# Transposing V for four heads at once in an early-fusion kernel

## The chip, the core and the metric

The kernel runs on one core of a Trainium2 chip. The metric is the device time of one execution in microseconds; lower is better. Three runs of the kernel before gave 5780.77, 5788.44 and 5793.42 us, median 5788.44.

## The reference

Sixty-four images are computed. Each image becomes 143 patch tokens and a class token, 128 text tokens are put behind them, and the 272 tokens of 128 values pass through a self-attention block of eight heads with 16 values each, a mixture of eight experts with the two best chosen, a second attention with a running memory across images, and a last layer with one of sixteen experts. Only the first attention matters here:

```python
h = jnp.concatenate([_L0_tok_ref(x, W, b, cls_token, pos_emb), txt], axis=1)   # 64 x 272 x 128
# _L0_attn_ref, on the normalised h
Q, K, V = x @ Wq.T + bq, x @ Wk.T + bk, x @ Wv.T + bv
Q, K, V = (a.reshape(B * H, L, dh) for a in (Q, K, V))                         # no transpose: 34 tokens make a head
attn = jax.nn.softmax(jnp.einsum('bqd,bkd->bqk', Q, K) * dh ** -0.5, axis=-1)
context = jnp.einsum('bqk,bkd->bqd', attn, V).reshape(B, L, D)
```

The reshape takes heads from rows of the token matrix: a head is 34 tokens of 128 values, read as 272 rows of 16.

## The kernel before, in words

The program has three stages, one after the other: `images` (patches, first attention, experts, features for the memory), `memory` and `experts_out`. The change lies in `images`, which is a loop over rounds. Round i works on the attention of image i, on the end of the attention of image i - 1 and the beginning of that of image i + 1 (the lists `first`), on the experts of image i - 2, and on the features of images i - 3 and i - 4. Each engine has its own program, written out by hand in its own order, and the engines meet at semaphores; an engine stops at a wait, and all that stands behind it in its program waits too.

A round on PE (the function `Round` of the tensor block) begins with waits for v, for h2 of image i - 3, which closes the round before on DVE, and for the maximum of head 0. Then PE computes the scores of head 1 (`scores`, L508), transposes V (L578) and waits for VectorE's copy of it. After that come the eight heads: scores of head h + 2, one step of the list `first`, `maxima` (L559, a transpose that brings the row maxima to SBUF by way of ACT), `shifted` (L523, the scores transposed and less the maximum, for ACT's exponentials), and another step of `first`. Steps 0 to 6 of `first` are the product with wo (L433), the mean of the layer norm (L397), the variance (L404) and the spread of the inverse deviation (L413). Behind the heads come eight experts: two products up (L542), two down (L549), and a broadcast of the gate (L612), with the steps of the list `second` between them. `values` (L534) multiplies the exponentials with V, for heads 0 to 3 within the heads and for heads 4 to 7 at the experts' beginning.

V of an image is stored to memory by SyncE (L307), read back as `vd` with head, row and token in other places (L319), and lies there as 17 partitions: row 0 holds ones, which give the softmax's sums, rows 1 to 16 the values; the columns are head by head, 272 each. PE transposes each head in three pieces of 91, 91 and 90 columns into bank 5 of PSUM, 24 transposes in all, and VectorE copies the 408 columns into `vaug` in one instruction (L1035). In VectorE's program that copy stands behind the end of the round before (h2 at L1064, a reciprocal at L955, and the product of the denominators, `divide`, at L961) and ahead of the maximum of head 1 (L1025), which in turn releases PE's scores of head 2.

Bank 4 holds the contexts of four heads, and the broadcast gates among the experts. Bank 5 holds the maxima's rows among the heads, and the experts' sum among the experts.

SyncE issues every transfer of the round in one order: images and text to come, contexts of heads 0 to 3, v and the parts of q and k, contexts of heads 4 to 7, then `load_heads` (v, a wait for the stored q and k, and six loads of them), the softmax's sums (`den`) and the contexts (`cfm`), the features and h2.

Of the kernel before, what the change touches and what calls it, by code (L numbers as in the profile page):

```python
# [24 lines left out]
L = LX + TXT  # L25
KC = 768 // 128
H = 8
DH = D // H
# [8 lines left out]
RT = -(-L // 3)  # L37
# [16 lines left out]
CTX_ROWS = 3 * 32 + DH + 1  # L54
# [32 lines left out]
def images(nc, x, txt, tok_w, pos, vecs, wqkv, wo, wr, br, w1, w2, b2, wp, ident, tri, expert_rows, h2_d, feat_d):  # L87
# [7 lines left out]
    with ctx:  # L95
# [49 lines left out]
        ks = sb("ks", [ROWS, 2, H, L], bf16)  # L145
        vd = sb("vd", [DH + 1, H, L])
        vaug = sb("vaug", [RT, H, 3, DH + 1])
# [63 lines left out]
        v_in = sem("v_in")  # L211
# [81 lines left out]
        def _(sp):  # L293
# [22 lines left out]
            def load_heads(b, f):  # L316

                sp.wait_ge(v_stored, (b + 1) * 16)
                sp.dma_start(vd[1:DH + 1, :, :].rearrange("d h (j t) -> d h j t", j=H),  # L319
                             v_d.rearrange("(j d) (h t) -> d h j t", j=H, h=H)).then_inc(v_in, 16)  # L320
                sp.wait_ge(qk_stored, (b + 1) * 16 * H)
                for row, part, n in GROUPS:
                    rows = slice(row, row + n * DH)
                    sp.dma_start(qs[rows, f, :, :], qk_d[:, 0, part, :, :].unsqueeze(1).to_broadcast([DH, n, H, L]))\
                      .then_inc(qk_in, 16)
                    sp.dma_start(ks[rows, f, :, :], qk_d[:, 1, 0:n, :, :]).then_inc(qk_in, 16)
# [53 lines left out]
            load_x(0)  # L380
            load_text(0)
            sp.wait_ge(tok_mm, 1)
            load_x(1)
# [9 lines left out]
        def _(pe):  # L393
# [133 lines left out]
            def values(b, c):  # L527

                pe.wait_ge(probs, b * H + 4 * c + 4)
                if c:  # L530
                    pe.wait_ge(ctx_out, b * 2 + 1)
                for t, (k0, nk) in enumerate(KT):
                    for g in range(4):
                        last = mm(P[32 * g:32 * g + DH + 1, 4, 0:L], vaug[0:nk, 4 * c + g, t, :],  # L534
                                  pT[0:nk, 4 * c + g, t, :], start=(t == 0), stop=(t == 2), tile_position=(0, 32 * g))
                last.then_inc(pv_mm, 1)
# [26 lines left out]
            class Round:  # L563
                eng = pe

                def __call__(self, i, p):
                    heads, experts = there(i), there(i - 2)
                    if heads:
                        pe.wait_ge(v_in, (i + 1) * 16)
                        if known(i, 3):  # L570
                            pe.wait_ge(h2_ready, i - 2)
                        pe.wait_ge(max_ready, i * H + 1)
                        scores(i, 1, p)

                        for h in range(H):
                            for t, (k0, nk) in enumerate(KT):
                                c = (h * 3 + t) * (DH + 1)
                                last = nc.tensor.transpose(P[0:nk, 5, c:c + DH + 1], vd[:, h, k0:k0 + nk],  # L578
                                                           ident_s[0:DH + 1, 0:DH + 1])
                        last.then_inc(v_tr, 1)  # L580
                        pe.wait_ge(vaug_ready, i + 1)
                        maxima(i, 0)
# [311 lines left out]
        def _(dve):  # L894
# [133 lines left out]
            class Round:  # L1028
                eng = dve

                def __call__(self, i, p):
                    heads, experts = there(i), there(i - 2)
                    if heads:
                        dve.wait_ge(v_tr, i + 1)
                        V.tensor_copy(vaug[:, :, :, :], P[0:RT, 5, 0:H * 3 * (DH + 1)].rearrange(  # L1035
                            "p (h t d) -> p h t d", h=H, t=3)).then_inc(vaug_ready, 1)
                        maximum(i, 1)
# [35 lines left out]
            V.memset(ks[BLOCKS:ROWS, :, :, :], 1.0).then_inc(consts_set, 1)  # L1073
            V.memset(vd[0:1, :, :], 1.0).then_inc(consts_set, 1)
            V.memset(P[:, :, :], 0.0).then_inc(consts_set, 1)
# [805 lines left out]
```

## Time and profile before

| | before |
|---|---|
| runs, median (lowest to highest) | 5788.44 us (5780.77 to 5793.42) |
| the profiled execution, its device time | 5792.87 us |
| its span, first to last instruction | 5791.1 us |
| PE busy | 4818.0 us, 83% |
| DVE / ACT / POOL busy | 2837.8 / 2413.3 / 1761.3 us |
| mean granted clock of TensorE | 0.753 of 2.4 GHz |
| DMA, mean | 58 GB/s |

The busy shares are those of the whole span. The matmuls' ends are modelled, so the start of one instruction to the start of the next on the same engine says more than an instruction's own length where they follow each other without a gap. The clock is granted at one of two levels, 1.2 GHz (shown as 0.50) and 2.4 GHz (1.00); a stretch that holds both shows a mean. The first two thirds of the span are the 64 rounds, the rest the memory stage and the last experts.

### The profile page before, as it was taken

What the parts mean: (1) busy time and instruction counts of PE and PEld (TensorE: products, weight loads), DVE (VectorE), ACT (ScalarE), POOL (GpSimd) and SP (SyncE); (2) the same over time, 40 slices, a digit from 0 to 9 for tenths busy, and PEclk for the clock granted to TensorE, in tenths of its full rate; (3) what the DMA queues carried; (4) which work ended last, traced back from release to release, by engine and by line L of the source; (5) the groups of instructions that cost most, each with busy time, mean ns of one, the idle gap of its engine ahead of it and who ended that gap; (6) DMA issues with size and microseconds to landing.
All of it is one profiled execution on the core that took longest, in us unless ns stands there. A gap on an engine that the chain in (4) does not pass through costs nothing. (4 is left out here: it accounts for less than half of the span.)

```text
span 5791.1 us, 137105 instructions
## 1 busy us (share of the span) xinstructions
PE 4818.0 (83%) x51650; PEld 3683.6 (64%) x51650; DVE 2837.8 (49%) x5053; ACT 2413.3 (42%) x4906; POOL 1761.3 (30%) x3442
## 2 busy tenths in 40 slices
PE   4788888888888888888888888888688898899666
PEld 3566666666666666666666666665477787788555
DVE  2344444444444444444444444444376666666455
ACT  1344444444444444444444444444333333332333
POOL 1234333333333333333333333333322111111000
PEclk8788887887887888888788788887655555555666
DMA  4433443443443443453354354342322222221221
GB/s 61 49 55 52 58 64 49 55 68 49 55 66 52 54 65 54 53 63 57 51 59 63 50 58 65 49 56 49 81 57 68 66 61 61 61 61 29 74 65 59
DMA packets 721021, 336.29 MB, mean 58 GB/s; under 512 B 567260, under 2 KB 660532, under 8 KB 720332
## 3 DMA queue, kind: packets, MB, share of 16 engines
q1 hardware_dynamic: 720716, 331.74, 37.2%
q8 instruction: 251, 4.11, 0.3%
q14 instruction: 54, 0.44, 0.0%
HBM read 197.34 MB, written 134.25 MB: 57 GB/s over the span
## 5 line engine op out<-in xcount | busy, mean ns | idle before, releaser
L1049 DVE TENSOR_TENSOR hs<-gl,P 128x544 f32<-128x544 f32 x512 | 368.6, 720 | 1036.0 <-ACT gl L853 696.0
L1025 DVE TENSOR_REDUCE nmx<-P 91x3 f32<-91x816 f32 x512 | 512.9, 1002 | 629.7 <-PE P L508 416.8
L542 PE MATMUL P<-x,w_s 128*128 128x272 f32 x2048 | 599.3, 417 | 13.5 <-ACT gl L853 13.5
L549 PE MATMUL P<-hs,w_s 128*128 128x272 f32 x2048 | 559.9, 396 | 56.3 <-DVE hs L1049 56.3
L853 ACT ACTIVATE gl<-P,vec_s 128x272 f32<-128x272 f32 x1024 | 436.7, 487 | 268.7 <-PE P L542 265.2
L846 ACT ACTIVATE qs<-P 3x272 bf16<-3x272 f32 x512 | 197.2, 385 | 797.0 <-PE P L559 792.4
L871 ACT ACTIVATE pT<-P 91x816 f32<-91x816 f32 x512 | 433.7, 847 | 145.4 <-PE P L523 140.1
L508 PE MATMUL P<-ks,qs 96*91 96x136 bf16 (+1 forms) x3072 | 392.3, 287 | 120.3 <-DMA ks<-qk_d 57.0
L542 PEld LDWEIGHTS P<-x,w_s 128*128 128x128 f32 x2048 | 377.1, 196 | 173.8 <-issue 65.2
L523 PE MATMUL P<-qs,ks 99*91 99x136 bf16 (+1 forms) x3072 | 378.6, 279 | 111.6 <-ACT pT L871 109.8
L549 PEld LDWEIGHTS P<-hs,w_s 128*128 128x128 f32 x2048 | 379.6, 190 | 142.3 <-DVE hs L1049 70.0
L733 POOL TENSOR_TENSOR rstd<-sd,mhalf_s 91x6 f32<-91x6 f32 (+1 forms) x132 | 170.9, 1295 | 921.1 <-ACT sd L781 921.1
L508 PEld LDWEIGHTS P<-ks,qs 96*91 96x91 bf16 (+1 forms) x3072 | 326.9, 171 | 175.3 <-issue 58.5
L1474 POOL TENSOR_TENSOR gram<-gram,mask_s 128x512 f32<-128x512 f32 x136 | 181.5, 1334 | 831.8 <-ACT gram L1399 831.8
L523 PEld LDWEIGHTS P<-qs,ks 99*91 99x91 bf16 (+1 forms) x3072 | 283.1, 159 | 183.8 <-issue 95.3
L559 PE MATMUL P<-ident_h,nparts 91*3 91x91 bf16 (+1 forms) x1536 | 180.6, 242 | 251.0 <-POOL nparts L665 199.3
L1533 DVE TENSOR_TENSOR inv<-inv,tmp 128x62 f32<-128x62 f32 (+15 forms) x527 | 349.1, 662 | 18.6 <-DVE tmp L1531 0.7
L559 PEld LDWEIGHTS P<-ident_h,nparts 91*3 91x3 bf16 (+1 forms) x1536 | 84.0, 90 | 404.6 <-POOL nparts L665 223.9
L1531 DVE TENSOR_TENSOR tmp<-low,inv 128x62 f32<-128x62 f32 (+15 forms) x527 | 325.2, 617 | 29.1 <-issue 10.0
L645 POOL TENSOR_TENSOR nparts<-nmx,ones_s 91x3 bf16<-91x3 f32 x512 | 99.9, 195 | 757.4 <-DVE nmx L1025 693.5
L413 PE MATMUL P<-diag,ones_s 91*128 91x91 f32 x1536 | 282.6, 354 | 34.5 <-DVE diag L910 34.5
L413 PEld LDWEIGHTS P<-diag,ones_s 91*128 91x128 f32 x1536 | 263.5, 263 | 47.3 <-DVE diag L910 47.0
(200 smaller groups left out, 9111.8 us busy)
## 6 DMA issues: line engine op xcount, KB each, us to landing
kin<-feat_d SPq DMA_DIRECT2D x68, 768.0 KB, 8.8
feat_d<-feat SPq DMA_DIRECT2D x128, 318.5 KB
xb<-in_x SPq DMA_DIRECT2D x64, 429.0 KB, 3.3
qk_d<-parts SPq DMA_DIRECT2D x512, 51.0 KB, 6.8
feat_d<-feat SPq DMA_DIRECT2D x64, 315.0 KB
qs<-qk_d SPq DMA_DIRECT2D x64, 204.0 KB, 3.8
ks<-qk_d SPq DMA_DIRECT2D x64, 204.0 KB, 4.2
rd<-read_d SPq DMA_DIRECT2D x192, 45.5 KB
```

Of the source, the lines that this page charges most:

```text
L413: last = mm(P[:, 6 + half, s:s + RT], ones_s[0:RT, :], diag[:, half, t, :], start=True, stop=True)
L508: last = mm(P[0:nk, a, t * HALF:(t + 1) * HALF], qs[0:BLOCKS, f, h, k0:k0 + nk], ks[0:BLOCKS, f, h, a * HALF:(a + 1) * HALF], start=True, ...
L523: last = mm(P[0:nk, 2 + a, t * HALF:(t + 1) * HALF], ks[:, f, h, k0:k0 + nk], qs[:, f, h, a * HALF:(a + 1) * HALF], start=True, stop=True)
L542: last = mm(P[:, 2 * (e % 2) + k, 0:L], w1_s[:, e, k * D:(k + 1) * D], x2[:, p, :], start=True, stop=True)
L549: last = mm(P[:, 5, 0:L], w2_s[:, e, k, :], hs[:, e % 2, k, :], start=False, stop=(e == E1 - 1 and k == 1))
L559: last = mm(P[0:PARTS, 5, k0:k0 + nk], nparts[0:nk, h % 2, t, :], ident_h[0:nk, 0:nk], start=True, stop=True)
L853: A(gl[:, e % 2, k, :], P[:, 2 * (e % 2) + k, 0:L], ACT.Gelu, bias=vec(f"b1_{2 * e + k}")).then_inc(gelu_done, 1)
L871: A(pT[:, h, :, :].rearrange("p t (a c) -> p a t c", a=2), P[0:RT, 2:4, 0:3 * HALF].rearrange("p a (t c) -> p a t c", t=3), ACT.Exp, scale ...
L1025: V.tensor_reduce(nmx[:, h % 2, :], P[0:RT, 0:2, 0:3 * HALF].rearrange("p a (t c) -> p t a c", t=3), AX.XY, ALU.max, negate=True).then_inc ...
L1049: V.tensor_tensor(hs[:, e % 2, :, :], gl[:, e % 2, :, :], P[:, 4, 0:L].unsqueeze(1).to_broadcast([128, 2, L]), ALU.mult)\
L1531: chain.link(V.tensor_tensor(step, low[:, below, :, s:s + 1].to_broadcast(shape), inv[:, s:s + 1, :, 0:s + 1].to_broadcast(shape), ALU.mult))
L1533: chain.link(V.tensor_tensor(inv[:, below, :, 0:s + 1], inv[:, below, :, 0:s + 1], step, ALU.add))
```

## The change

Four heads stand under each other in SBUF: `vd` has 113 partitions in place of 17, head g of a group of four at partitions 32g + 1 to 32g + 16, and a row of ones ahead of each, so that one transpose of 113 partitions by 91 columns turns four heads. There are two groups of four and three pieces of columns, six transposes in all, the first three into bank 5 and the other three into bank 4. VectorE copies each bank by itself as soon as it is filled, leaving out the partitions between the heads, which after the transpose are columns. The load of v becomes four transfers, one for each place in the group. PE's wait ahead of the maxima is for the first copy, and the wait for the second moves to the first use of V, at head 5. The whole of `vd` is set to one at the beginning, in place of its first row, and SyncE waits for that.

```diff
-        vd = sb("vd", [DH + 1, H, L])
+        vd = sb("vd", [CTX_ROWS, 2, L])
@@ load_heads (SyncE)
-                sp.dma_start(vd[1:DH + 1, :, :].rearrange("d h (j t) -> d h j t", j=H),
-                             v_d.rearrange("(j d) (h t) -> d h j t", j=H, h=H)).then_inc(v_in, 16)
+                src = v_d.rearrange("(j d) (c g t) -> g d c j t", j=H, c=2, g=4)
+                for g in range(4):
+                    sp.dma_start(vd[32 * g + 1:32 * g + DH + 1, :, :].rearrange("d c (j t) -> d c j t", j=H), src[g])\
+                      .then_inc(v_in, 16)
@@ start of SyncE's program
             load_text(0)
+            sp.wait_ge(consts_set, NSET)
             sp.wait_ge(tok_mm, 1)
@@ values (PE)
                 if c:
                     pe.wait_ge(ctx_out, b * 2 + 1)
+                else:
+                    pe.wait_ge(vaug_ready, b * 2 + 2)
@@ Round (PE)
-                        pe.wait_ge(v_in, (i + 1) * 16)
+                        pe.wait_ge(v_in, (i + 1) * 16 * 4)
...
-                        for h in range(H):
+                        for c in range(2):
                             for t, (k0, nk) in enumerate(KT):
-                                c = (h * 3 + t) * (DH + 1)
-                                last = nc.tensor.transpose(P[0:nk, 5, c:c + DH + 1], vd[:, h, k0:k0 + nk],
-                                                           ident_s[0:DH + 1, 0:DH + 1])
-                        last.then_inc(v_tr, 1)
-                        pe.wait_ge(vaug_ready, i + 1)
+                                last = nc.tensor.transpose(P[0:nk, 5 - c, 128 * t:128 * t + CTX_ROWS], vd[:, c, k0:k0 + nk],
+                                                           ident_s[0:CTX_ROWS, 0:CTX_ROWS])
+                            last.then_inc(v_tr, 1)
+                        pe.wait_ge(vaug_ready, i * 2 + 1)
                         maxima(i, 0)
@@ Round (DVE)
-                        dve.wait_ge(v_tr, i + 1)
-                        V.tensor_copy(vaug[:, :, :, :], P[0:RT, 5, 0:H * 3 * (DH + 1)].rearrange(
-                            "p (h t d) -> p h t d", h=H, t=3)).then_inc(vaug_ready, 1)
+                        for c in range(2):
+                            dve.wait_ge(v_tr, i * 2 + c + 1)
+                            V.tensor_copy(vaug[:, 4 * c:4 * c + 4, :, :], P[0:RT, 5 - c, 0:384].rearrange(
+                                "p (t g x) -> p g t x", t=3, g=4)[:, :, :, 0:DH + 1]).then_inc(vaug_ready, 1)
                         maximum(i, 1)
@@ start of DVE's program
-            V.memset(vd[0:1, :, :], 1.0).then_inc(consts_set, 1)
+            V.memset(vd[:, :, :], 1.0).then_inc(consts_set, 1)
```

## Rows read from the trace of the kernel before

**Rows 1.** The page: busy time of each engine, and slices of the span.

```profile
PE 4818.0 (83%) x51650; PEld 3683.6 (64%) x51650; DVE 2837.8 (49%) x5053; ACT 2413.3 (42%) x4906; POOL 1761.3 (30%) x3442
...
PEclk8788887887887888888788788887655555555666
```

**Rows 2.** Busy time in six rounds: us, PE, PEld, DVE, ACT, POOL, clock, DMA.

```profile
1669.08:1735.22 66.14, 58.29 (x361) 41.20 (x359) 28.86 (x52) 29.13 (x60) 23.95 (x51) 0.77 0.41 54
1735.22:1797.89 62.67, 54.21 (x361) 38.67 (x359) 28.90 (x52) 28.96 (x60) 23.92 (x51) 0.84 0.43 57
1797.89:1859.82 61.93, 53.22 (x360) 38.12 (x358) 28.78 (x52) 28.96 (x60) 23.96 (x51) 0.83 0.43 58
1859.82:1921.53 61.71, 52.89 (x360) 38.24 (x358) 28.90 (x52) 28.96 (x60) 23.91 (x51) 0.83 0.45 58
1921.53:1982.99 61.46, 52.75 (x361) 38.24 (x359) 28.78 (x52) 28.96 (x60) 23.96 (x51) 0.83 0.43 58
1982.99:2044.55 61.56, 52.75 (x360) 38.24 (x359) 28.91 (x52) 28.95 (x60) 23.92 (x51) 0.83 0.43 58
```

**Rows 3.** Timeline, start of a round: start, us, engine, line, operation, idle before, releaser.

```profile
1667.92 0.44 DVE L1064 TENSOR_TENSOR h<-h,P 128x272 f32<-128x272 f32 x1 [0.24 <-PE P L549]
...
1669.08 2.29 PE L578 MATMUL P<-ident_s,vd 17*91 17x17 f32 x24
...
1669.30 0.44 DVE L961 TENSOR_TENSOR cfm<-cfm,den 128x272 f32<-128x272 f32 x1
...
1671.42 0.58 DVE L1035 COPY vaug<-P 91x408 f32<-91x408 f32 x1 [1.67 <-PE P L578]
1671.92 0.99 DVE L1025 TENSOR_REDUCE nmx<-P 91x3 f32<-91x816 f32 x1
...
1672.13 0.39 PE L559 MATMUL P<-ident_h,nparts 91*3 91x91 bf16 x3 [0.75 <-DVE vaug L1035]
...
1672.96 0.91 PE L508 MATMUL P<-ks,qs 96*91 96x136 bf16 x6 [0.45 <-DVE nmx L1025]
```

**Rows 4.** Timeline of PE in the next round.

```profile
1735.22 1.82 PE L578 MATMUL P<-ident_s,vd 17*91 17x17 f32 x24
...
1738.62 0.91 PE L508 MATMUL P<-ks,qs 96*91 96x136 bf16 x6 [0.55 <-DVE nmx L1025]
...
1750.21 0.39 PE L559 MATMUL P<-ident_h,nparts 91*3 91x91 bf16 x3 [3.12 <-POOL nparts L665]
```

**Rows 5.** Prices: bursts of transposes with their clock, and a strided copy (minimum, median, maximum).

```profile
4501.52:4502.99 1.47, 1.47 (x14) 1.14 (x7) 0.79 (x4) 1.25 (x2) 0.12 (x1) 0.50 0.06 11
5442.97:5443.97 1.00, 1.00 (x13) 1.00 (x13) 0.00 (x0) 0.51 (x2) 0.00 (x0) 1.00 0.00 0
...
L1539 DVE COPY invT<-P x34: 1011/1015/1049, 4242.7 to 5345.1; 128x512 f32<-128x512 f32 x34
```

**Rows 6.** Busy time before and behind the clock's fall in three rounds; one late stretch.

```profile
1670.40:1680.30 9.90, 8.70 (x53) 6.36 (x53) 4.91 (x8) 3.89 (x7) 1.91 (x9) 0.50 0.15 48
1735.30:1738.30 3.00, 2.02 (x27) 1.77 (x27) 1.88 (x4) 0.19 (x1) 0.00 (x0) 1.00 0.60 182
1738.60:1745.20 6.60, 6.58 (x36) 4.62 (x37) 3.39 (x6) 2.82 (x4) 1.91 (x9) 0.50 0.01 3
...
1921.60:1922.70 1.10, 1.10 (x18) 1.10 (x18) 0.56 (x2) 0.00 (x0) 0.00 (x0) 1.00 0.63 155
1922.90:1929.40 6.50, 5.30 (x34) 4.01 (x34) 3.32 (x6) 2.48 (x5) 1.92 (x9) 0.50 0.19 69
...
1700.90:1711.10 10.20, 10.20 (x42) 5.24 (x41) 2.08 (x4) 4.11 (x8) 0.89 (x1) 0.50 0.92 38
```

**Rows 7.** SyncE's issues of v and q in a round; landing of v, all rounds.

```profile
2026.25 0.61 SPq L319 DMA_DIRECT2D vd<-v_d  x1
...
2030.89 0.56 SPq L324 DMA_DIRECT2D qs<-qk_d  x1
...
DMA to landing us min/median/max: 5.4/6.2/8.4
```

## The prediction

> **What bounds the kernel now.** I read the page's busy shares and slices first, then six rounds of the image stage, then the start of two of those rounds instruction by instruction, then the prices, then the queue of SyncE. PE is the busiest engine by far, 83% of the span, and nothing else is over 49% [rows 1]. The slices show the stage in which the change lies: some two thirds of the span at a granted clock that moves between 0.7 and 0.8, ahead of two stages that the change doesn't touch [rows 1]. That stage is 64 rounds. Six of them in a row, cut at the first V transpose of each, take 66.14, 62.67, 61.93, 61.71, 61.46 and 61.56 us [rows 2], 375.47 in all and 62.58 in the mean. The reader is to see two things there: DVE, ACT and POOL have less than half of a round each, and the one round of 66.14 has a lower clock, 0.77 against 0.83 or 0.84, and more PE time, 58.29 against 52.75, for the same work.
>
> A busy PE isn't a full one, so I look at the start of a round. In the round that begins at 1669 us PE runs the second head's scores, then the 24 transposes from 1669.08; DVE can copy them only at 1671.42, and its maximum of the second head's scores stands behind that copy and starts at 1671.92; PE's next scores (1672.96) wait for that maximum [rows 3]. Between the transposes and those scores PE has only one small burst, 0.39 us. So from the first transpose to the third head's scores there are 3.88 us, and each of them is on the path: transposes, copy, maximum, scores. The round of 1735 us has the same order and needs 3.40 us, from 1735.22 to 1738.62, as its transposes take 1.82 rather than 2.29 [rows 4]. What follows is in order on PE behind those scores: the product with wo, which starts the layer norm's chain, and at the end of that chain PE stands 3.12 us for POOL [rows 4]. That wait hides nothing of a gain, since its chain begins behind the scores too. The end of the round is PE's run through eight experts.
>
> **The change part by part.**
> *Transposes.* 24 small ones (17 columns moving) go, 1.82 to 2.29 us. Six with 113 columns moving come. No row has this shape. From below, the transposes of the last stage (91 columns moving) come 12 in 1.00 us at granted clock 1.00, start of the burst to start of the next line (whose first product is the thirteenth in the row's count), 0.083 each [rows 5]; scaled by 113/91 that is 0.10 each and 0.62 for six (an estimate). From above, those of the memory stage (128 columns) come six in 1.47 us at clock 0.50, cut in the same way (the row's count takes in the tails of their neighbours), 0.245 each [rows 5]. At the start of a round the clock is 1.00 for the first microsecond and more [rows 6], so I take 0.10: 0.31 us for the first three, 0.62 for six.
>
> *Copy.* One copy of 408 columns (0.58 us recorded, the maximum 0.50 behind its start [rows 3]) becomes two of 204, each from its own bank. DVE operations that read PSUM take 0.44 us at 272 columns [rows 3] and the copy 0.58 at 408: some 0.001 us for a column, so 0.37 for 204, and 0.29 from start to start with the same overlap. The source is now strided; the strided copy of the memory stage takes 1.015 us for 512 columns [rows 5], which makes 0.40 for 204 and is the upper bound.
>
> *What is late next.* Ahead of the copy DVE still has the reciprocal and the product of the denominators, which end at 1669.30 + 0.44, 0.66 us after the first transpose [rows 3]; with the overlap seen there the first copy can start at 0.60. The first three transposes are done at 0.31, and from the last transpose's start to the copy I allow the 0.3 us that lie between (24 transposes in 2.29 recorded, 2.34 to the copy). So PE and DVE are ready together, at 0.60. Second copy at 0.90 (transposes done 0.62 + 0.3 = 0.92), maximum at 1.21, and 1.04 later (1671.92 to 1672.96) the scores, at 2.25. Against 3.88 and 3.40 that is a gain of 1.63 and 1.15, 1.39 in the mean, and 64 rounds make 89 us. With the transposes at 0.245 the second copy starts at 1.77, the scores at 3.10, the gain is 0.78 and 0.30, and 64 rounds make 35. With strided copies at 0.40 each the gain is 0.2 less, 13 us over all rounds. Neither bound reaches below zero.
>
> *The load of v.* One transfer of 136 KB becomes four of 34 KB, the same runs of 34 values. SP issues it at 2026.25 in 0.61 us and then stands until 2030.89 for the stores of q and k [rows 7]; four issues of up to 0.64 end at 2028.8, so the wait covers them with 2 us to spare. Were it gone, six loads of q and k, then the loads of the denominators and contexts, would come 1.9 us later; and nothing says that DVE, which takes the denominators only at the round's end, would have to wait for them. Landing takes 5.4 to 8.4 us [rows 7], and v is wanted 18 us after issue. Cost nothing.
>
> *Waits and the rest.* PE's wait ahead of the first maxima now needs only the first copy, more than a microsecond sooner. The wait ahead of the first context (head 5) is for a copy that ended long before: nothing. Bank 4, used by the second three, was last read by the experts' products, which PE's wait for h2 at the top of the round already covers: nothing. The memset and SP's wait for constants come once, ahead of a first round that waits for loads: nothing.
>
> *What the clock does with 89 us.* The rounds aren't equal because the granted clock isn't. It falls to 0.50 shortly after the transposes: between 3.1 and 3.4 us into the round of 62.67, and between 1.2 and 1.4 into that of 61.46 [rows 6]; the rounds between them in length come between them in time too [rows 2]. So here a later fall goes with a longer round. A round that gets shorter brings the next one's transposes earlier against the fall; the fall then comes later into the round, and the round gets longer again. In the rounds of 61.46 and 61.56 the fall hardly moves any more, and next to it the sequence breaks: in the round that begins at 1669, where the fall comes before 1.3, there is another half-speed stretch from 31.8 us on, among the experts, 10.2 us of PE without a gap [rows 6], and the round takes 66.14, which is 4.58 more than 61.56. I expect that shorter rounds settle just where the fall keeps its place, at 61.46, and stay short of the break. The first eight rounds get the whole 1.39, 11 us; the other 56 go from 62.58 to 61.46, 1.12 each, 63 us. Sum 74.
>
> The profiled execution took 5792.9 us around its span of 5791.1, 4.4 above the median of the runs, 5788.4. Against its own time the sum gives 5719, against the median 5714; I say 5715.
>
> **The rivals.**
> A, the forecast: rounds of 61.46, 5700 to 5735. Chance 0.42.
> B, the clock gives more. All of the path's gain is 5700. If the half-speed stretch after the transposes goes in some rounds, as there is less idle time ahead of it, more: 10.2 busy us at half speed cost 4.58, so 0.45 each, and the 6.58 busy us of one such stretch [rows 6] cost up to 3.0; in a third of the rounds that is 60 us, 5640. For it: PE stands idle less where the clock falls. Against: about a microsecond of idleness stays. Chance 0.25.
> C, the break stays: one round in six at 66.14, the others at 61.46, mean 62.24, 0.34 less for 56 rounds and 11 for the first, 30 us, 5758. For it: it has recurred with a period of six. Chance 0.14.
> D, the six large transposes take nearly as long as the 24: at 0.245 each, 35 us, 5753. Against it stands the burst at 0.083 at full clock. Chance 0.05. The Trainium skill has a rule on this, in TensorE: Matmul & The Clock Gate, Part 4: PE-mode transpose. It puts a 128x128 transpose in bf16 at about 275 ns inside a kernel and says that transposes don't count as activity for the clock. By the first, six would take 1.65 us (an estimate) and the path would gain 23 us, 5765; the burst of the last stage, 0.083, disagrees. By the second, the fall after the transposes would stay where it is and B would lose its larger half; no row here separates it, since the clock falls after small transposes that hardly stream anything.
> E, slower: the rounds settle where the extra stretch among the experts comes often. Its place is the stretch from 31.8 us on, its price 4.58 us a round. With the others at 61.46 it decides from 1.12/4.58, one round in four; in every second one the mean is 63.75, 1.17 more than now, 66 less the 11 of the first rounds: 5843. For it: the settling point lies next to the break. Chance 0.10.
> F, no difference: the gain of the path is lost at a later wait, for instance on the layer norm's chain. Against it, that chain starts behind the same scores. Chance 0.04.
>
> **How the numbers follow.** A measurement tells about 0.2% from no change, so under 5777 is faster and over 5800 slower. A to D, 0.86, are faster, less 0.01 for their ends: 0.85; F and that end 0.05; E 0.10. The range takes in A, C, D and most of B, from 5650 to 5778, and leaves out E, F and the lower end of B.
>
> **What would show it.** Right: in the profile after, six transposes in about 0.6 us, two copies of about 0.37 on DVE right behind the product of the denominators, and 2.2 to 2.4 us from the first transpose to the third head's scores; rounds of 61.4 to 61.5 with one and the same fall of the clock and no extra stretch among the experts. Wrong in the path: over 3 us to the scores. Wrong in the clock: rounds whose mean isn't near 61.46 though the path is 1.2 to 1.6 shorter; under it is B, over it C or E. SP's row for qs would show the load of v uncovered if it came directly behind the fourth issue.

## The result and the profile after

The changed kernel takes 5699.76 us (median of 4 runs, 5694.42 to 5701.67); the kernel before took 5788.59 beside it. The ratio is 0.9846, with a 95% interval of 0.9829 to 0.9863: 88.8 us faster. The forecast was 5715 with a range of 5650 to 5778, and faster with a chance of 0.85. The sign and the range held, and the rounds came out as in rival A, the likeliest case; the time itself lies 0.2 us below A's 5700 to 5735, at the 5700 that rival B gave for the whole gain of the path. But these 89 us are not the 89 that the path was thought to bring. What follows shows that the clock took back a part of them, and that the first eight rounds and the stages behind the rounds came out shorter than they were put at.

The profiled execution of after took 5694.42 us, 1.8 of them outside its span, so it lies 5.3 below the median of the runs. Its page, the busy time of each engine, answers [rows 1]:

```profile
PE 4734.2 (83%) x50498; PEld 3589.3 (63%) x50498; DVE 2838.8 (50%) x5117; ACT 2412.2 (42%) x4906; POOL 1767.3 (31%) x3442
```

Nothing has changed places: PE still has 83%, and it lost 84 busy us. The granted clock of the image stage is read better from the rows below than from the slices of [rows 1], where a digit 7 or 8 takes in all from 0.7 to 0.9: in rounds 8 to 62 it is 0.82 before and 0.83 after. To see where the span got shorter I cut both executions at three instructions: the first V transpose of round 0, that of round 8, that of the last round (round 63), and the end. The columns are those of [rows 2]. First before, then after:

```profile
59.09:542.69 483.60, 379.48 (x2616) 276.55 (x2615) 194.56 (x344) 197.28 (x399) 153.46 (x372) 0.80 0.42 50
542.69:3982.60 3439.91, 2968.21 (x19680) 2131.04 (x19679) 1586.26 (x2806) 1594.12 (x3300) 1316.52 (x2805) 0.82 0.43 57
3982.60:5791.10 1808.50, 1455.10 (x29303) 1264.39 (x29301) 1042.97 (x1885) 618.14 (x1200) 285.01 (x253) 0.60 0.25 60
```

```profile
60.50:525.30 464.80, 357.52 (x2474) 258.16 (x2473) 194.84 (x352) 197.16 (x399) 153.53 (x372) 0.81 0.43 52
525.30:3903.64 3378.34, 2906.25 (x18692) 2053.67 (x18689) 1585.72 (x2861) 1593.11 (x3300) 1316.78 (x2805) 0.83 0.45 58
3903.64:5692.60 1788.96, 1455.38 (x29286) 1265.79 (x29283) 1045.54 (x1886) 618.18 (x1200) 290.68 (x253) 0.60 0.25 61
```

The loads ahead of round 0 take 1.4 us more, the first eight rounds 18.8 less, the following 55 rounds 61.6 less, and from the last round's transposes to the end it is 19.5 less: 98.5 in all. The last of these holds, besides the last rounds, only stages that the change doesn't touch, with the same busy time on PE.

The start of two rounds, for [rows 3]:

```profile
1999.78 0.77 PE L582 MATMUL P<-ident_s,vd 113*91 113x113 f32 x6
2000.10 0.44 DVE L965 TENSOR_TENSOR cfm<-cfm,den 128x272 f32<-128x272 f32 x1
2000.46 0.64 DVE L1040 COPY vaug<-P 91x204 f32<-91x204 f32 x2
...
2001.02 0.99 DVE L1029 TENSOR_REDUCE nmx<-P 91x3 f32<-91x816 f32 x1
2002.06 0.80 PE L511 MATMUL P<-ks,qs 96*91 96x136 bf16 x5 [0.83 <-DVE nmx L1029]
...
2061.06 0.77 PE L582 MATMUL P<-ident_s,vd 113*91 113x113 f32 x6
2061.48 0.44 DVE L965 TENSOR_TENSOR cfm<-cfm,den 128x272 f32<-128x272 f32 x1
...
2063.61 0.69 PE L511 MATMUL P<-ks,qs 96*91 96x136 bf16 x4 [0.83 <-DVE nmx L1029]
```

The path is the one that was forecast, nearly to the hundredth: six transposes (0.77 to the end of the last, 0.101 from the start of one to the start of the next), two copies of 0.64 together, 0.56 from the first one's start to that of the maximum, and 2.28 us from the first transpose to the third head's scores. Every second round needs 2.56: there DVE's product of the denominators ends 0.86 into the round in place of 0.76, and the first copy starts 0.07 behind that end and not 0.08 ahead of it, with the branch of the loop, which holds two rounds, between them in DVE's program. The mean, 2.42, is 1.22 less than the 3.64 of the two rounds of [rows 3, 4].

From round 8 on all rounds are like these two, and I call them settled; the columns are those of [rows 2]:

```profile
1999.78:2061.06 61.28, 52.92 (x344) 37.42 (x342) 28.74 (x53) 28.96 (x60) 23.96 (x51) 0.83 0.45 58
2061.06:2122.66 61.60, 52.80 (x343) 37.30 (x341) 28.96 (x53) 28.96 (x60) 23.94 (x51) 0.83 0.44 58
```

The mean of the two is 61.44, against 62.58 in [rows 2]; over all 55 rounds it is 61.42 against 62.54. The round of 66.14 has gone, and the second stretch among the experts [rows 6] with it: nine of the 55 rounds had it before, none has it after. PE is busy for 52.9 us in a round, as before (52.75), though 24 transposes of some 2 us became six of 0.77. So something else got longer. Lay a round of before of nearly the same length, the one at 1921.53 in [rows 2], beside the one at 1999.78. PE's timeline, first before, then after:

```profile
1921.54 2.19 PE L578 MATMUL P<-ident_s,vd 17*91 17x17 f32 x24
...
1925.31 0.91 PE L508 MATMUL P<-ks,qs 96*91 96x136 bf16 x6 [0.45 <-DVE nmx L1025]
...
1928.87 1.06 PE L397 MATMUL P<-h,mean_w 128*128 128x272 f32 x2
...
1930.31 0.29 PE L559 MATMUL P<-ident_h,nparts 91*3 91x91 bf16 x3
...
1946.41 1.69 PE L534 MATMUL P<-pT,vaug 91*17 91x272 f32 x24
1947.93 0.29 PE L559 MATMUL P<-ident_h,nparts 91*3 91x91 bf16 x3
```

```profile
2005.61 1.22 PE L400 MATMUL P<-h,mean_w 128*128 128x272 f32 x2
...
2007.66 0.39 PE L564 MATMUL P<-ident_h,nparts 91*3 91x91 bf16 x3
...
2023.76 2.49 PE L539 MATMUL P<-pT,vaug 91*17 91x272 f32 x24
2026.08 0.29 PE L564 MATMUL P<-ident_h,nparts 91*3 91x91 bf16 x3
```

After is 1.49 us ahead at the scores (2.28 against 3.77 into the round) and still 1.5 at the products with mean_w (5.83 against 7.34). These take 1.44 us before, from the start of the line to the next, and 2.05 after: 0.61 is gone. The first contexts take 1.52 before and 2.32 after: 0.80 more is gone, and of 1.49 there is 0.08 left. Both are the last instructions that a half-speed stretch catches, and after it catches more of them. The granted clock (third number from the end) over the products with mean_w and over the contexts before, and over the contexts after:

```profile
1928.87:1930.30 1.43, 1.43 (x6) 0.93 (x4) 1.00 (x1) 1.25 (x2) 0.16 (x1) 0.73 0.00 0
1946.40:1947.90 1.50, 1.50 (x25) 0.67 (x25) 1.00 (x1) 0.00 (x0) 0.20 (x1) 0.90 0.00 0
...
2023.76:2026.00 2.24, 2.24 (x25) 0.94 (x25) 1.00 (x1) 0.00 (x0) 0.72 (x4) 0.57 0.00 0
```

After, the products with mean_w lie wholly at half speed, inside the stretch of the next row. PE's clock and busy time in the first of these stretches, in after, which answers the round of 61.46 in [rows 6]:

```profile
2002.00:2008.40 6.40, 6.34 (x34) 4.38 (x35) 3.17 (x7) 2.83 (x4) 1.91 (x9) 0.50 0.14 52
```

Before, the fall came 1.2 us into the round, and part of that half-speed stretch lay on PE's wait for the copy and the maximum, where half speed costs nothing: 5.30 us busy of 6.50. After, the fall comes at 2.2, when that wait is nearly over, and the stretch of the same length lies on work: 6.34 busy of 6.40. That is how the clock takes back what the path gives.

SyncE in the same round of after, for [rows 7]:

```profile
2041.36 2.57 SPq L321 DMA_DIRECT2D vd<-v_d  x4
2047.65 0.55 SPq L326 DMA_DIRECT2D qs<-qk_d  x1
```

The four issues end at 2043.93 and the loads of q and k wait until 2047.65: the wait covers them with 3.7 us to spare.

### The profile page after: what moved, and what is told of

Read it like the earlier page. It is cut to its first block and busy times, and to the rows that moved or that the text cites. A ratio compares the mean times of both kernels' runs of the same rounds, so it can differ in the third digit from the quotient of the medians.

```text
span 5692.6 us, 135290 instructions
## 1 busy us (share of the span) xinstructions
PE 4734.2 (83%) x50498; PEld 3589.3 (63%) x50498; DVE 2838.8 (50%) x5117; ACT 2412.2 (42%) x4906; POOL 1767.3 (31%) x3442
## 5 line engine op out<-in xcount | busy, mean ns | idle before, releaser
L547 PE MATMUL P<-x,w_s 128*128 128x272 f32 x2048 | 581.3, 407 | 15.8 <-ACT gl L857 15.8
```

What stands on the lines that cost most here:

```text
L547: last = mm(P[:, 2 * (e % 2) + k, 0:L], w1_s[:, e, k * D:(k + 1) * D], x2[:, p, :], start=True, stop=True)
```

## The experiments

Twelve kernels, all with the whole computation; the products, transposes and copies that some of them add are not used by anything. The table has each kernel's median, its ratio to the kernel before on the same chip with the 95% interval, and, of its profiled execution, the three stretches of the account above.

| kernel | median us | ratio | rounds 0-7 | rounds 8-62 | rest |
|---|---|---|---|---|---|
| before | 5788.59 | 1 | 483.6 | 3439.9 | 1808.5 |
| after | 5699.76 | 0.9846 [0.9829, 0.9863] | 464.8 | 3378.3 | 1789.0 |
| e1_split_copy | 5729.96 | 0.9889 [0.9872, 0.9905] | 484.8 | 3378.5 | 1805.3 |
| e2_one_copy | 5697.94 | 0.9843 [0.9826, 0.9859] | 465.3 | 3378.5 | 1792.6 |
| e3_late_06 | 5679.73 | 0.9795 [0.9776, 0.9814] | 482.1 | 3347.9 | 1795.3 |
| e4_fill_products | 5591.58 | 0.9654 [0.9638, 0.9671] | 459.4 | 3269.2 | 1801.8 |
| e5_fill_transposes | 5590.40 | 0.964 [0.9622, 0.9658] | 469.3 | 3268.2 | 1794.8 |
| e6_fill_all | 5360.77 | 0.926 [0.9245, 0.9276] | 434.7 | 3064.3 | 1789.1 |
| e7_before_fill | 5737.72 | 0.9904 [0.9887, 0.992] | 489.0 | 3378.6 | 1808.2 |
| e8_before_fill_all | 5774.44 | 0.9962 [0.9947, 0.9977] | 472.6 | 3430.9 | 1806.3 |
| e9_fill_more | 5328.57 | 0.9191 [0.9176, 0.9207] | 432.2 | 3040.2 | 1797.5 |
| e10_fill_more_late | 5401.01 | 0.9316 [0.9301, 0.9332] | 444.9 | 3108.5 | 1789.1 |
| e11_long_program | 5544.66 | 0.957 [0.9554, 0.9586] | 455.9 | 3222.1 | 1804.5 |
| e12_before_shifted | 5605.08 | 0.9678 [0.9656, 0.97] | 468.0 | 3278.4 | 1797.0 |

### Does the settled round depend on the path? (e1, e2, e3)

**e1_split_copy** is the kernel before with its 24 small transposes, now in two banks with a copy of each (shortened; the two copies and the wait ahead of the first contexts are left out):

```
-    for h in range(H):
+    for c in range(2):
+        for h in range(4): ...      # P[0:nk, 5 - c, o:o + DH + 1]
+        last.then_inc(v_tr, 1)
-    pe.wait_ge(vaug_ready, i + 1)
+    pe.wait_ge(vaug_ready, i * 2 + 1)
```

> The kernel before with one part of the change: the 24 small transposes stay, but the first twelve go to bank 5 and the other twelve to bank 4, and VectorE copies each bank by itself (0.29 us behind the last transpose in place of 0.50). Theory S, settling: any shortening of the start of a round, however small, moves the rounds to where the clock's fall keeps its place, so from the ninth round on they take 61.44 us as they do in the changed kernel, with no further half-speed stretch among the experts: 5788 - 56 x 1.13 - 64 x 0.2 x 8/64 = about 5723. Theory P, the path alone: 0.2 us in each of 64 rounds, 13 us, 5775, with the six-round pattern and its round of 66 still there.

5729.96 us, where theory S had 5723. In the mean of rounds 8 to 62 the scores come 3.58 us after the first transpose, against 3.63 in the kernel before and 2.42 in after, so the path is shorter by 0.05 us in the mean (0.2 are gained only in a few of the first rounds, 3.19 against 3.40). Yet the 55 rounds behind the eighth take what they take in after; the row of the whole stretch:

```profile
544.04:3922.53 3378.49, 2903.90 (x19681) 2104.73 (x19679) 1592.72 (x2861) 1590.69 (x3300) 1312.64 (x2805) 0.83 0.44 58
```

3378.49 against 3378.34, and none of the 55 rounds has the second stretch among the experts. So in the settled rounds the whole change, with 1.2 us of path, brings no more than this does. What it has over e1 in the rounds are the first eight, 464.8 against 484.8.

**e2_one_copy** is after with one copy of 408 columns from both banks, behind all six transposes (shortened):

```
-    for c in range(2):
-        dve.wait_ge(v_tr, i * 2 + c + 1)
-        V.tensor_copy(vaug[:, 4 * c:4 * c + 4, :, :], P[0:RT, 5 - c, ...
+    dve.wait_ge(v_tr, i + 1)
+    V.tensor_copy(vaug..."p (c g) t x -> p c g t x", P[0:RT, 4:6, 0:384]...
```

> The changed kernel with its second half undone: six transposes, but one copy of both banks behind all six, 408 columns in 0.50 us. On the path that is the same to 0.1 us (two copies take 0.56 from the start of the first to the maximum). Both theories: 61.44 us in a settled round and a total within 10 of 5700; if the split into two banks and two copies were what gains, 5720 or more.

5697.94 us, rounds of 61.32 and 61.56, and again 3378.45 for the stretch: two copies in place of one bring nothing that these runs can tell.

**e3_late_06** is after with a longer path, two spare copies between the two real ones:

```
+    for o in range(2 * c):
+        V.tensor_copy(spare[:, o, :, :, :], P[0:RT, 5 - c, 0:384]...)
     V.tensor_copy(vaug[:, 4 * c:4 * c + 4, :, :], P[0:RT, 5 - c, 0:384]...)
```

> The changed kernel with two more copies of the second bank, into a spare tile, ahead of the maximum: some 0.56 us more on the path of each round. Theory S: the rounds stay at 61.44 us in the mean, the fall of the clock only comes earlier or later in them; 5700 to 5706. Theory P: 64 x 0.56 = 36 us more, 5736.

The scores come at 2.83 and 3.10, 0.55 later than in after, and the kernel is *faster*: 5679.73 us, with an interval of the ratio that lies just under that of after. Neither theory had that. (Its profiled execution, 5687.38, is the slowest of its four.) Its rounds follow a cycle of six; four of them in a row:

```profile
665.85:726.44 60.59, 51.53 (x343) 36.40 (x342) 29.31 (x55) 28.95 (x60) 23.95 (x51) 0.86 0.46 59
726.44:788.26 61.82, 52.22 (x344) 37.01 (x342) 29.52 (x55) 28.96 (x60) 23.92 (x51) 0.83 0.42 58
788.26:846.75 58.49, 49.14 (x343) 35.23 (x342) 29.27 (x55) 28.96 (x60) 23.95 (x51) 0.91 0.45 61
846.75:907.64 60.89, 51.30 (x343) 36.30 (x342) 29.51 (x55) 28.96 (x60) 23.92 (x51) 0.86 0.44 59
```

The other two take 61.43 and 62.00. These rounds don't come to rest; the six repeat to the end, with a mean of 60.87. In the third of them the clock stays at 1.00 for the first 11.6 us and falls only behind that, and it takes 58.49. So the settling is real but it isn't a law: 0.55 us more of path put the kernel into another cycle, 0.56 us a round below. That is 30.5 us over the settled stretch; the first eight rounds give 17.3 of it back.

### Why does the clock fall? (e4, e5, e7)

**e4_fill_products** is after with one product ahead of PE's wait for the first copy and one behind the first maxima, so that PE's two gaps in [rows 3] are filled:

```
     last.then_inc(v_tr, 1)
+    mm(P[:, 2, 0:L], mean_w[:, :], wp_s[:, 0:L], start=True, stop=True)
     pe.wait_ge(vaug_ready, i * 2 + 1)
     maxima(i, 0)
+    mm(P[:, 2, 0:L], mean_w[:, :], wp_s[:, 0:L], start=True, stop=True)
```

> The changed kernel with a product of constants (128x128 by 272 columns, 0.5 us, into bank 2, which nobody reads before it is written anew) in each of the two gaps of PE behind the transposes, one ahead of the first maxima and one behind them. If the clock falls there because PE is idle between the transposes and the third head's scores, the half-speed stretch of 6.8 us that follows goes away, rounds come near the 58.2 to 58.5 us that the fifth to seventh round of the changed kernel have without that stretch, and the time is about 5700 - 56 x 3.1 = 5526. If the fall has another reason (theory P): no change, 5700, or up to 30 more where a product delays the maxima.

5591.58 us, 108 less than after, with more work on PE. Two of its rounds, the usual kind and the rarer one, and the first 11.3 us of the former:

```profile
1290.70:1348.99 58.29, 49.91 (x348) 35.59 (x346) 28.93 (x53) 28.89 (x60) 23.86 (x51) 0.91 0.45 61
...
1406.84:1469.41 62.57, 54.39 (x347) 37.66 (x346) 29.01 (x53) 28.98 (x60) 23.86 (x51) 0.84 0.46 57
...
1290.70:1302.00 11.30, 7.44 (x70) 5.29 (x68) 7.51 (x13) 5.26 (x9) 3.92 (x12) 1.00 0.17 57
```

The half-speed stretch directly behind the transposes is gone: in all 55 rounds of after the clock falls within the first 5 us, in none of e4. So behind the six large transposes what brings it are the gaps at the start of the round. The stretch that follows stays; there the clock falls some 11 us into the round, during PE's wait of 3.12 us for POOL [rows 4]. And every fourth to sixth round has one more among the experts, as in the round of 62.57; these keep the time above the 5526 that the first theory gave.

**e5_fill_transposes** has five 128x128 fp32 transposes in each of the two places in place of the product:

```
+    for _ in range(5):
+        nc.tensor.transpose(P[:, 2, 0:128], wp_s[:, 0:128], ident_s[:, :])
```

> As the kernel with products in the gaps, but with five transposes of 128x128 in each gap (0.5 us, into the same bank). If transposes keep the clock up as products do, the same as there: about 5526. If transposes do not count for the clock, as the Trainium skill says (TensorE: Matmul & The Clock Gate, Part 4: PE-mode transpose), the fall stays at 2.0 to 2.2 us into the round, the rounds at 61.44, and the time at 5700.

5590.40 us, the same as with products, and the clock behaves in the same way; the start of a round:

```profile
1180.50:1189.30 8.80, 7.46 (x75) 5.75 (x73) 6.47 (x12) 4.99 (x8) 1.91 (x9) 1.00 0.23 73
```

So five transposes of 128 columns hold the granted clock here as a product of 272 does; again none of the 55 rounds has a fall in its first 5 us. The rule of the Trainium skill that the prediction weighed (TensorE: Matmul & The Clock Gate, Part 4: PE-mode transpose), that transposes don't count as activity for the clock as products do, gave 5700 here; the measurement differs by 109 us and decides, for these fp32 transposes (the page's example is bf16).

**e7_before_fill** is e4's edit on the kernel before, with its 24 small transposes.

> The kernel before with a product of constants in each of the two gaps behind its 24 transposes. If the clock's fall behind the transposes is most of what a round can win there, this comes near the changed kernel with the same two products: 5591 plus the path's 1.2 us in 64 rounds, some 5670. If the change's own gain is a matter of the path alone and the clock does not mind, 5790.

5737.72 us, 68 more than expected. The fill that keeps the clock up behind six large transposes in every round doesn't do it behind 24 small ones: in 28 of the 55 rounds the clock falls within the first 5 us, and in 27 there is a stretch among the experts. Two rounds of its cycle of four, and the stretch of 55 rounds:

```profile
1286.10:1346.24 60.14, 52.48 (x364) 37.27 (x362) 28.75 (x52) 28.96 (x60) 23.96 (x51) 0.89 0.47 60
1346.24:1408.78 62.54, 55.05 (x365) 38.58 (x363) 29.01 (x52) 28.96 (x60) 23.91 (x51) 0.84 0.43 57
...
548.83:3927.43 3378.60, 2963.39 (x19901) 2096.62 (x19899) 1586.52 (x2806) 1592.64 (x3300) 1316.55 (x2805) 0.86 0.45 58
```

The last row is the remarkable one. The rounds differ by 2.4 us, and their sum is again 3378.6. After, e1, e2 and e7 come to the same 61.43 in the mean to within 0.005 us, with paths from 2.4 to 3.9 us and different patterns of clock. What is held is the mean period, then, not the place of the fall in each round as the prediction put it. What holds it, these runs don't show.

### A steady clock: what is the path worth by itself? (e6, e9, e10)

**e6_fill_all** adds products in the other gaps of PE among the heads:

```
+def keep(b, h, place):
+    ...
+    for _ in range({(1, "s"): 1, (2, "m"): 5, (6, "s"): 1, (7, "s"): 2}.get((h, place), 0)):
+        mm(P[:, 4, 0:L], mean_w[:, :], wp_s[:, 0:L], start=True, stop=True)
```

("m" stands ahead of the maxima of the next head, "s" ahead of the shifted scores.)

> The changed kernel with products of constants in all of PE's gaps among the heads: the two behind the transposes, one ahead of the second head's shifted scores, five (2.7 us) while PE waits for the inverse deviation, and three while it waits for the last two heads' exponentials. If gaps of PE are what lowers the clock, the half-speed stretches at 11 to 22 us and at 28 to 38 us into a round go as well, the rounds come to about 54 to 55 us and the time to some 5350 to 5400. If the gaps matter only at the transposes: 5591, as with two gaps filled.

5360.77 us, inside the 5350 to 5400 expected; the 55 rounds take 55.7 in the mean.

**e9_fill_more** does the same with three of 512 columns in the largest gap and one in that of the fifth head (shortened):

```
+short = {(1, "s"): 1, (2, "m"): 1, (6, "s"): 1}
+long = {(2, "m"): 3, (4, "m"): 1, (7, "s"): 1}
```

> The changed kernel with all gaps filled and the fifth head's gap too (1.25 us of PE waiting for the maxima), and with longer products in fewer instructions. One round in three still had a half-speed stretch of 3.4 us behind that gap and took 56.4 to 57.2 us against 54.9 of the others. If the gap is its cause, all rounds come to 54.7 to 55.0 and the time to about 5361 - 64 x 0.8 = 5310; if not, 5360.

5328.57 us, the best of all, 0.9191 of the kernel before, and between the 5310 and the 5360 that were expected with and without that gap as a cause. Four of the 55 rounds still have a half-speed stretch, and the others alternate between some 54.8 and 55.6. One of them:

```profile
1267.36:1321.97 54.61, 51.76 (x363) 34.48 (x362) 28.51 (x53) 28.69 (x60) 24.01 (x51) 1.00 0.48 66
```

The clock is 1.00 all through it; PE does the work of a round and ten unused products in less busy time than after needs for the round alone.

**e10_fill_more_late** is e9 with four spare copies on the path, as in e3; the scores come 1.1 us later (at 3.39 and 3.63 in place of 2.28 and 2.56).

> The same with four more copies of the second bank, into a spare tile, ahead of the maximum: 1.12 us more on the path of each round, here with a clock that doesn't move. Theory P, the path by itself: 64 x 1.12 = 72 us more than the same kernel without them. If the path at the start of a round is hidden by something else even without the clock: under 30 more.

5401.01 us, 72.4 more, and 64 rounds of 1.12 are 72. The agreement is better than the reason. A round with a half-speed stretch, one of the same kind without, and the stretch:

```profile
1184.73:1241.77 57.04, 53.16 (x365) 35.51 (x362) 29.66 (x57) 28.79 (x60) 24.09 (x51) 0.97 0.48 63
1297.96:1353.70 55.74, 51.86 (x363) 34.51 (x362) 29.63 (x57) 28.73 (x60) 24.08 (x51) 1.00 0.48 64
...
1190.05:1193.35 3.30, 3.30 (x14) 2.21 (x13) 1.99 (x4) 2.04 (x2) 0.99 (x5) 0.50 0.00 0
```

The undisturbed rounds of e10 are 55.74 and 56.19, those of e9 mostly 54.8 and 55.6, so of 1.1 us of path some 0.77 reach the round; where the rest is absorbed stays open. The other part of the loss is the clock's: 22 of the 55 rounds have such a stretch, 1.3 us each (57.04 against 55.74 for a round of that kind), against 4 in e9. Even here path and clock don't come apart altogether, but the sign is plain and the size is near the path's.

### The same filling without the change (e8, e11, e12)

**e8_before_fill_all** is e6's edit on the kernel before.

> The kernel before with products in all of PE's gaps among the heads, as many as in the changed kernel with all gaps filled. Where the clock does not fall in either, the difference of the two is the path of the change without the clock: 3.40 less 2.28 to 2.57, so 0.8 to 1.1 us a round and 53 to 72 us in all. If the difference is near zero, something else ends last at the start of a round.

5774.44 us, far off. The rounds alternate, and in every second one PE stands still:

```profile
535.17:602.22 67.05, 56.18 (x382) 39.39 (x380) 29.30 (x53) 29.02 (x60) 24.08 (x51) 0.88 0.44 64
602.22:661.55 59.33, 54.97 (x382) 38.91 (x381) 28.02 (x50) 28.73 (x60) 24.14 (x51) 0.93 0.39 51
...
601.46 0.84 PE L508 MATMUL P<-ks,qs 96*91 96x136 bf16 x6 [7.09 <-issue]
...
q8 instruction: 493, 8.08, 0.6%
```

The 7.09 us end at no event that the profile shows. The queue that carries instructions has 493 packets where the kernel before has 251, and 244 of them lie in rounds 8 to 62, where the kernel before has 6. All 27 stalls behind the first rounds begin within 0.6 us of the start of such a packet and end 1.1 to 1.6 us behind the end of one. So this run says nothing of the path: it has a cost of its own.

**e11_long_program** asks whether the length of the loop is that cost: e6 with three of its products replaced by 24 small transposes, so that PE has as many instructions in two rounds as in e8 (1645 against 1640).

```
-    (2, "m"): 5
+    (2, "m"): 2
+    for _ in range(24 if (h, place) == (2, "m") else 0):
+        nc.tensor.transpose(P[0:RT, 4, 0:DH + 1], wp_s[0:DH + 1, 0:RT], ident_s[...])
```

> The changed kernel with all gaps filled, but three of the five products in the largest gap replaced by 24 small transposes (17 columns), so that PE has as many products and transposes in a round as the kernel before had with all gaps filled, 22 more than the kernel before. There PE stood some 7 us every second round with no releaser in the trace, and the queue of instructions carried 493 packets in place of 251. If the length of PE's program is the cause: the same stalls and packets here, and some 200 us more than the 5361 with products. If it is the single load of v or the single copy of the kernel before: no stalls, 5361 and up to 60 more for weaker filling.

5544.66 us, no such stall and 250 packets: length alone isn't it. The 184 us over e6 are near the 200 that were expected for stalls and yet have another cause, the clock: it falls while the small transposes run, where it stayed up with products in their place. They run from 1231.98 to 1234.15, with no gap of PE ahead of them or behind; a stretch from the last of them on:

```profile
1233.80:1244.50 10.70, 10.67 (x73) 8.94 (x76) 3.49 (x6) 4.67 (x8) 5.57 (x17) 0.52 0.00 0
```

**e12_before_shifted** is e8 with 64 small transposes once ahead of the loop, which moves the loop by 128 of PE's instructions:

```
+for _ in range(64):
+    nc.tensor.transpose(P[0:RT, 2, 0:DH + 1], wp_s[0:DH + 1, 0:RT], ident_s[...])
 start(0, 0)
```

> The kernel before with products in all gaps among the heads, and 64 small transposes (128 instructions of PE) once, ahead of the first scores, where PE waits for q and k anyway; the loop of the rounds then lies elsewhere in PE's program, with the same instructions in it. The changed kernel with more instructions in a round did not stand still, so the length alone is not the cause of the 7 us at every second round. If the place of the loop in the program is: no such stalls, some 250 packets of instructions, and what is left against 5361 is the path of the change at a steady clock, 0.8 to 1.1 us a round, 5414 to 5433. If not: stalls, some 490 packets and about 5774 as before.

5605.08 us: the stalls are gone with 253 packets, 6 of them in rounds 8 to 62, so the same loop has them at one place in the program and not at another. The expected 5414 to 5433 failed, and the start of a round shows why:

```profile
1124.60:1126.00 1.40, 1.40 (x21) 1.40 (x21) 0.61 (x2) 0.00 (x0) 0.00 (x0) 0.98 0.63 151
1126.00:1134.00 8.00, 8.00 (x39) 5.64 (x39) 4.04 (x6) 3.20 (x5) 1.90 (x9) 0.50 0.15 54
```

The clock falls during the 24 small transposes, and the next 8 us, in which PE has no gap, go at half speed. It falls within the first 5 us in 38 of the 55 rounds, and in none of e6. With the same filling the change is therefore worth 5605 less 5361, 244 us. How much of it is path can only be bounded: the scores come 4.25 us after the first transpose in the mean of e12 and 2.42 in e6, and 64 times 1.83 would be 117; but where the clock holds in e12 they come at 3.41, and 64 times 0.99 are 63. The rest is in the main the clock, which stays up behind the large transposes and falls with the small ones.

## Why the prediction was right, and where it was right by luck

**Durations: right.** Transposes at 0.10 each were taken from the burst of the last stage [rows 5] and not from the one at 0.245; copies at 0.29 from start to start; third head's scores at 2.25. Measured: 0.101 from start to start, 0.28, 2.28. What was missed is the second kind of round, 2.56, where the copies start 0.27 later; the gain is 1.22 in the mean rather than 1.39.

**SyncE's four issues at nothing: right**, with 3.7 us to spare in place of 2.

**The clock settles the rounds at 61.46: right for this change, for a reason only half understood.** 55 rounds came to 61.42 in the mean, and 61.6 us less than before where 63 was forecast for 56. The break, the round of 66.14 in every six, stayed away, so rivals C and E fell. That the settled period doesn't follow the path is shown by e1 and e7, and the two places where 1.41 of 1.49 us are given back stand in the timeline: a half-speed stretch that used to lie on an idle wait now lies on work. But the prediction said that the fall keeps its place in the round; e7 shows that the mean period is held while the falls move about, and e3 that a kernel can as well drop into another cycle. Which cycle a given path falls into stays open; nothing in the trace of before would have told that 0.55 us more are better than none.

**First eight rounds: mis-sized, 18.8 in place of 11.** The path's 1.39 was taken for each of eight. But rounds 0 and 1 gave 6.9 us and rounds 4 to 6 gave 9.7. In after rounds 4 to 6 had no half-speed stretch directly behind the transposes, and round 1 none before 9.8 us, while before it was there. Round 6 of after and 7 us near its start, then the half-speed stretch of the same round before, from 1.5 us after its first transpose on:

```profile
406.61:464.77 58.16, 48.89 (x343) 35.14 (x342) 28.71 (x53) 28.91 (x60) 23.96 (x51) 0.91 0.45 63
...
409.00:416.00 7.00, 5.14 (x54) 3.94 (x54) 4.39 (x7) 4.87 (x8) 2.18 (x10) 1.00 0.12 43
...
421.20:427.60 6.40, 5.20 (x33) 3.91 (x33) 3.32 (x6) 2.48 (x5) 1.91 (x9) 0.50 0.20 68
```

That is rival B's mechanism: each of rounds 4 to 6 became 3.2 to 3.3 us shorter, the path's share in it, where B gave up to 3 for the stretch. It came in a few of the first rounds rather than in a third of 64.

**The rest of the span: not in the sum, 19.5.** Some 3 of it belong to the last rounds, up to where the memory stage's first copy of invT starts (260.1 us behind the last round's first transpose before, 256.9 after). The other 16 arose in stages that the change doesn't touch: from the first of the 34 copies of invT to the last, the memory stage took 1102 us before and 1086 after. Over the fourteen traces it took between 1086 and 1104; the five kernels with 24 small transposes in place of the six large ones lie between 1093 and 1104, the others between 1086 and 1103, so the two groups overlap. Their means, 1100 and 1094, differ by 6, so a part of the 16 may hang on the change, in a way that no run separates. Before has one of the longest of these stretches and after the shortest. The rounds and the loads ahead of them make 79 us of the 98.5, against 74 forecast, and the profiled pair shows the change 10 us better than the medians do (88.8). That this and the first eight rounds bring the total to the 89 us that the path was priced at is luck.

**Rival D was wrong by both its parts.** The six large transposes come 0.1 apart. Each is recorded at 0.26 us, but the next one starts long before it ends, so six lengths don't add up to the 1.65 that D had by its first rule. By the second the clock would fall behind them whatever fills the gaps; it holds in e4, and with transposes as the filling in e5. For B the prediction named what stood against it, that about a microsecond of idleness stays, and that was so: in after the stretch stayed in all 55 rounds, and e4 and e5 show that it goes from every round once the two gaps are filled.

## What to carry to other kernels

When the granted clock moves within a repeating round, a gain on the path is not the gain in time: lay a round before beside a settled one after, line by line, and look where the lead is lost, since a half-speed stretch that lay on a wait can come to lie on work. Price the clock first: in this kernel products that nobody reads, put into PE's idle gaps, brought 371 us (e9 against after), four times what the tuned path brought. And before a difference of a per cent is explained, add up the stretches that the change doesn't touch.

## What the runs showed of the hardware

Transposes can hold TensorE's clock like products: five of 128 columns in a gap did what one product of 272 did (5590.40 and 5591.58 us), while with 24 transposes of 17 columns the clock fell to 0.50 within the first 5 us in 38 of 55 rounds, in the one shown although PE had no gap in the 8 us that followed (e12).

Four kernels whose paths to the scores lie at 2.4 (after, e2), 3.6 (e1) and 3.9 us (e7) ran 55 rounds in 3378.3 to 3378.6 us; a fifth, with 3.0 (e3), in 3347.9.

A loop can cost 7 us in every second round for where it lies in the program: with 64 instructions more ahead of it in the source, 128 on the engine, the stalls and half of the packets of the instruction queue (493 to 253) went. In the rounds of e8 that queue moved 244 packets, in those of e12 6, and every stall ended 1.1 to 1.6 us behind a packet. That PE waits for its own instructions there is what this suggests; the profile shows only that no event releases it.
